# A recommender tower: the gram's code entered once at the start, twelve unused products ahead of the first table, weight loads moved behind the last tables

**Trace summary.** The page is one execution under the profiler, slowest core; times in us unless marked ns, Lnnn a source line. Parts: engine busy times, 40 slices in busy tenths (PEclk is TensorE's granted clock), DMA queues, the critical chain, the costliest instruction groups (busy, mean ns, idle before and its releaser), DMA issues.

```text
span 117.6 us, 3460 instructions
## 1 busy us (share of the span) xinstructions
PE 93.8 (80%) x1487; PEld 80.3 (68%) x1487; DVE 71.8 (61%) x85; ACT 64.3 (55%) x110; POOL 66.4 (56%) x70
## 2 busy tenths in 40 slices
PE   0019999999995599975629999999998899753993
PEld 0017788887772478855529999779996699553990
DVE  4099999999988999391067014895331934047021
ACT  5059799999929989948000564905820185101021
POOL 2077777777777677777777677677775000000000
PEclk9999999999999959997555999999999999999599
DMA  3999999899999999821112112212212000000000
GB/s 58 231 329 273 166 310 327 212 267 232 248 279 304 301 247 233 246 68 46 54 45 70 47 50 72 59 45 66 52 45 67 0 0 6 0 0 0 0 0 1
DMA packets 17246, 14.86 MB, mean 126 GB/s; under 512 B 2189, under 2 KB 14213, under 8 KB 17237
## 3 DMA queue, kind: packets, MB, share of 16 engines
q1 hardware_dynamic: 15077, 10.35, 34.4%
q0 software_dynamic: 2016, 4.13, 12.7%
q10 hardware_dynamic: 144, 0.26, 1.6%
HBM read 14.73 MB, written 0.00 MB: 125 GB/s over the span
## 4 chain that ended last, share of the span: by engine, by line
PE 58%; DMA 14%; ACT 10%; issue 9%; DVE 6%; SPq 1%; ACTq 0%
DMA tab<-in_tbl 14%; PE bank_h1a L286 14%; PE bank_gram L343 11%; PE bank_h1b L286 7%; PE bank_h1a L378 5%; PE bank_h1b L378 5%; PE bank_xt L301 4%; ACT distance L560 4%; PE bank_z L390 3%; PE bank_h L390 3%; DVE Zd L490 3%; ACT tab_hi L552 3%; ACT onehot L564 2%; DVE Zd L503 1%; PE bank_z L414 1%
## 5 line engine op out<-in xcount | busy, mean ns | idle before, releaser
L266 POOL DMA_INDIRECT emb<-in_tbl,ids_sb x63 | 65.7, 1042 | 23.0 <-issue 18.0
L466 DVE TENSOR_TENSOR onehot<-ids_bc,bank_gram 128x1536 fp32r<-128x1536 int32 (+1 forms) x18 | 29.1, 1661 | 3.7 <-DMA ids_bc<-in_ids_t 3.7
L286 PE MATMUL bank_h1a<-onehot,tab_hi 128*128 128x512 f32 (+3 forms) x48 | 13.8, 430 | 11.3 <-ACT tab_hi L552 8.4
L286 PEld LDWEIGHTS bank_h1a<-onehot,tab_hi 128*128 128x128 f32 (+1 forms) x48 | 9.1, 212 | 14.1 <-issue 9.7
L343 PE MATMUL bank_gram<-XT 128*27 128x27 f32 x1024 | 13.3, 203 | 4.3 <-issue 3.0
L560 ACT ACTIVATE distance<-ids_bc,neg_row_id 128x512 f32<-128x512 int32 (+2 forms) x25 | 15.9, 690 | 0.0
L343 PEld LDWEIGHTS bank_gram<-XT 128*27 128x27 f32 x1024 | 11.6, 116 | 6.2 <-issue 5.6
L552 ACT CAST tab_hi<-tab 128x1024 fp32r<-128x1024 f32 x11 | 11.5, 1048 | 6.8 <-DMA tab<-in_tbl 6.8
L490 DVE STREAM_TRANSPOSE Zd<-bank_gram 128x704 f32<-128x704 f32 x4 | 6.2, 1552 | 13.8 <-PE bank_gram L343 13.8
L480 DVE COPY XT<-bank_xt 128x512 f32<-128x512 f32 (+2 forms) x12 | 6.7, 554 | 12.9 <-PE bank_xt L301 12.9
L472 DVE TENSOR_TENSOR tab_lo<-tab,tab_hi 128x1024 fp32r<-128x1024 f32 x11 | 13.4, 1220 | 0.5 <-ACT tab_hi L552 0.5
(11 more groups left out here) (46 smaller groups left out, 107.9 us busy)
## 6 DMA issues: line engine op xcount, KB each, us to landing
tab<-in_tbl SPq DMA_DIRECT2D x11, 448.0 KB
ids_bc<-in_ids_t SPq DMA_DIRECT2D x10, 256.0 KB, 5.5
emb<-in_tbl,ids_sb POOLq DMA_INDIRECT x63, 3.4
w_sb<-in_w_pairs SPq DMA_DIRECT2D x1, 702.0 KB
tab<-in_tbl SPq DMA_DIRECT2D x11, 52.0 KB
w1d_sb<-in_w_dense SPq DMA_DIRECT2D x1, 512.0 KB, 6.4
w_sb<-in_w SPq DMA_DIRECT2D x1, 512.0 KB
ids_bc<-in_ids_t ACTq DMA_DIRECT2D x1, 256.0 KB, 5.0
```

Source lines behind the costliest of these rows:

```text
L266: pool.indirect_dma_start(out=emb[:, t % 2, slot, :], out_offset=None, in_=tables[f][:, :], in_offset=bass.IndirectOffsetOnAxis(ap=ids_sb[ ...
L286: last = nc.tensor.matmul(bank_h1[k % 2][:, columns(k)], part[0:rows_of(c), k % RING, c, :], onehot[0:rows_of(c), k % RING, c, columns(k)] ...
L466: nc.vector.tensor_tensor(onehot[0:P, k % RING, c:c + n, cols], ids.to_broadcast((P, n, size)), rows.to_broadcast((P, n, size)), ALU.is_eq ...
```

**Starting point.**

- time, median of 3 runs: 120.28 us (118.75 to 120.37)
- profiled execution: 119.44 us, span 117.6 us
- busy: PE 80%, VectorE 61%, ScalarE 55%, GpSimd 56%
- chain that ended last: PE 58%, DMA 14%, ScalarE 10%, issue 9%, VectorE 6%
- transfers: 14.86 MB; q1 (tables, ids, weights) 10.35 MB, q0 (gathers) 4.13 MB, q8 (instructions) 6 packets, 0.10 MB
- gathers: 63, each landing 3.4 us after its issue (median)
- eight products of a table, 49.69 us on: 2.00 us
- TensorE starts: 8.43 us; one-hot stage to 52.13 us

**Computes.**

```python
e = jnp.stack([tbl_f[ids[:, f]] for f in range(26)], axis=1)      # 512 x 26 x 128
combined = jnp.concatenate([dense[:, None, :], e], axis=1)        # 512 x 27 x 128
interactions = jnp.einsum('bfd,bgd->bfg', combined, combined)     # a gram of each sample
z = jnp.concatenate([dense, interactions[:, TRIU_I, TRIU_J]], axis=1)
h = jnp.concatenate([z, dense], axis=1)                           # 512 x 607
h = jnp.maximum(h @ W_top1 + b_top1, 0.0)                         # 512
h = jnp.maximum(h @ W_top2 + b_top2, 0.0)                         # 256
y = h @ W_top3                                                    # 512 x 1
```

**Patch.** Three things. The table loads: the first table's large transfer no longer waits until VectorE has zeroed the padding (the small one still does), and the three groups of weight loads follow tables 8, 9 and 10 instead of 4, 5 and 6. The program of TensorE: the gram's code is cut into two halves of 64 products, a branch from one to the other; in front of each half stands a short block, and TensorE passes through both at the start, on its way to the one-hot stage, which now stands behind the gram's code in the program. And twelve products of the identity with itself, into a bank that is overwritten later, run ahead of the first table.

```diff
+WARM_UP = 12
@@ def load_table(k):
-                if k == 0:
-                    sp.wait_ge(tab_padded, 1)
                 full = (CH - 1) * P
                 sp.dma_start(tab[:, k % RING, 0:CH - 1, :],
                              tables[PICKED[k]][0:full, :].rearrange("(c p) d -> p c d", p=P)).then_inc(tab_loaded[k], 16)
+                if k == 0:
+                    sp.wait_ge(tab_padded, 1)
                 sp.dma_start(tab[0:LAST, k % RING, CH - 1, :], tables[PICKED[k]][full:VOCAB, :]).then_inc(tab_loaded[k], 16)
@@
                 load_table(k)
                 if k == 3:
                     load_dense(1)
-                if 4 <= k < 7:
-                    load_weights(k - 4)
+                if k >= OH_TABLES - 3:
+                    load_weights(k - OH_TABLES + 3)
@@
-            def gram():
-                for i in range(P // QUADS):
+            def gram(first, end):
+                for i in range(first, end):
                     for s in range(QUADS):
                         b = s * ROWS + i
                         last = nc.tensor.matmul(bank_gram[s * ROWS:s * ROWS + SLOTS, i * ROWS:i * ROWS + SLOTS],
                                                 sample(b), sample(b), start=True, stop=True)
-                last.then_inc(gram_ready, 1)
+                if end == ROWS:
+                    last.then_inc(gram_ready, 1)
@@
-            pe.wait_ge(consts_ready, 2)
-            after = {1: 0, 2: 1, 3: 2, 4: 3, 5: 4, 6: 5}
-            for k in range(EARLY):
-                pick_rows(k)
-                if k in after:
-                    transpose_group(0, after[k])
-            transpose_group(1, 0)
-            wait_gram(0)
             pe_only = [mybir.EngineType.PE]
             tile_no = pe.alloc_register("tile_no")
             pe.reg_mov(tile_no, 0)
             pe.addr_align(256, max_nops=0)
-            pe.br("gram_of_tile")
+            pe.br("enter_first_block")
+            with nc.body("enter_first_block", valid_engines=pe_only):
+                pe.br("enter_second_block")
             with nc.body("gram_of_tile", valid_engines=pe_only):
-                gram()
+                gram(0, ROWS // 2)
+                pe.br("second_half_of_gram")
+            with nc.body("enter_second_block", valid_engines=pe_only):
+                pe.br("one_hot_stage")
+            with nc.body("second_half_of_gram", valid_engines=pe_only):
+                gram(ROWS // 2, ROWS)
                 pe.br_eq(tile_no, 0, "rest_0", "not_0")
...
+            with nc.body("one_hot_stage", valid_engines=pe_only):
+                pe.wait_ge(consts_ready, 2)
+                for _ in range(WARM_UP):
+                    nc.tensor.matmul(bank_xt[0][:, 0:P], ident[:, :], ident[:, :], start=True, stop=True)
+                after = {1: 0, 2: 1, 3: 2, 4: 3, 5: 4, 6: 5}
+                for k in range(EARLY):
+                    pick_rows(k)
+                    if k in after:
+                        transpose_group(0, after[k])
+                transpose_group(1, 0)
+                wait_gram(0)
+                pe.br("gram_of_tile")
             for t in range(TILES):
                 with nc.body(f"rest_{t}", valid_engines=pe_only):
                     after_gram(t)
```

**Estimate beforehand.** VectorE was taken to pace the kernel up to the first gram, then TensorE until the gathers bind. Savings of 3.5 + 1.6 + 0.7 + 1.6 = 7.4 us off 120.3 gave 112.9, predicted as 113.0 us, range 110.5 to 116.5.

**Effect.** New time over old: 0.9535, so faster.

The changed kernel takes 114.40 us (median of 4 runs, 113.16 to 115.3) against 119.53 us for the kernel before beside it: a ratio of 0.9535 with a 95% interval of 0.9403 to 0.9667, so 4.65% faster. Single runs of one kernel lie 2 to 4 us apart here; the ratios leave out disturbed runs and the medians do not, so a ratio and two medians need not agree to the per cent.

A forecast was written before the change was run, and what follows sets the result against it.

The forecast's parts named there:

- Table 6 no longer late, 3.5 us: One-hot stage: with weights behind the last tables, ScalarE's 2.1 us wait and 1.4 us of TensorE's slow low products go.
- VectorE sets the pace up to the gram: Before the first gram: VectorE's compares and splits run almost back to back and limit the stage; wait before table 6 0.30 us.
- Waits for code, 1.6 + 0.7 us: First gram: entry 0.5 and middle 1.1 us removed, plus a third (0.7) of the 2.1 us wait before the next stage.
- The clock, 1.6 of 3.4 us: First gram and table 9: at unslowed clock 2.36 instead of 4.13 and 2.8 instead of 4.45 us; 1.6 of 3.4 counted.
- The gathers as a floor: Later tiles: last gather issued at 89.27, landing 3.4 us later, 16.5 us more work; floor 109.5 in span, 112 in time.
- Twelve products: nothing: Before the first table: they make that table faster, but VectorE is then the limit, so 0 us counted.
- The way to the other side, early entries and refetched blocks: Entries delay TensorE some 4 us before table 0, gram's blocks are fetched again; gain eaten, 121 us; slower overall given 0.03.

**Why the prediction was right in its direction and too high in its sum.**

Main cause: the kernel became faster (119.53 to 114.40 us, ratio 0.9535) because TensorE no longer waits for its own code around the first gram, and because the weight loads no longer stand ahead of table 6. In the traces the gram's start to table 9 went from 7.32 to 4.02 us, the one-hot stage from 48.31 to 44.85 us. With the code's new place alone the kernel took 115.67 us beside 118.97 (ratio 0.978, 0.963 to 0.994) and showed the first of the two, 3.93 us. With the weights moved alone the stage also shrank, to 44.78 us, but the time did not move beyond its interval (ratio 0.999, 0.993 to 1.005): the gram then started while the weights were being moved, its wait for code in the middle grew from 1.05 to 3.25 us, and 9.62 us passed to table 9. So in the traces the weights' move pays only where that code has come before: with the code at its new place the stage was 47.11 us long with the weights as before and 44.85 with them moved. The times by themselves do not separate these two kernels, as their intervals meet (0.963 to 0.994, 0.940 to 0.967).

The forecast was 113.0 us (110.5 to 116.5), a sum of 7.4 us off 120.3; measured 114.40, within the range, with a gain of 5.1 us. That it came so close is partly luck: more was won than the sum had, and losses for which it had no term took the surplus and more. Point by point, in the profiled executions:

- **Table 6 no longer late, 3.5 us.** The size was right: from VectorE's first compare to the gram 3.46 us, of which about 0.2 is the entry of the gram, and 3.53 us with the weights moved alone. On TensorE the parts, forecast as 2.1 for the wait and 1.4 for slow products, came out at 1.92 (its work behind table 6's gap starts 33.76 us after the first compare before, 31.84 in the changed kernel) and 1.40 (3.42 and 2.02 us). But the forecast that VectorE sets the pace up to the gram holds for the changed kernel only, where it runs from table to table without a wait. Its own way to the last split ahead of the gram became only 1.35 us shorter (40.24 to 38.89). In the kernel before TensorE had fallen behind at table 6 and set the gram's start: its last low products began 3.63 us behind the start of that split, against 1.72 in the changed kernel. Nor is it shown that the slow products come of the late table: with the weights put back behind tables 4 to 6 ScalarE waited 1.94 us again, yet the eight low products behind it took 2.02 us, not 3.42.
- **Waits for code, 1.6 + 0.7 us.** Under-sized: 0.56 to 0.34 at the entry, 1.05 to 0 in the middle, 2.14 to 0.15 behind, 3.26 us in all. The step that failed was counting the last of them, the wait ahead of table 9, by a third: the code behind the gram's branch now stands right behind the one-hot stage, no packet of code moves between 45 and 62 us any more, and the wait goes nearly whole.
- **The clock, 1.6 of 3.4 us.** Right in size by luck. The 3.4 us were 1.65 of table 9 and 1.77 of the gram, and about half was counted. From table 9's first product to what follows it 2.93 instead of 4.29 us passed, at a granted clock of 1.00 instead of 0.66, so 1.36; but the gram without its wait took 3.87 instead of 4.13 us, so 0.26. The step that failed is taking the last gram's 2.36 us as what the clock would give the first: at a granted clock of 1.00 the first three grams of the changed kernel take 3.5 to 3.9 us, and the third gram of the kernel before already took 3.48 at that clock. What sets them is left open.
- **Nothing counted for the start.** This is the omission that cost most. The first compare began at 8.09 instead of 5.82 us, as the first ids landed 7.3 instead of 5.0 us after their issue; in the shorter execution profiled without the twelve products (span 112.0 us) it began at 7.31. The prediction saw the early code only as a delay of TensorE, and left out that the ids on which VectorE waits could come later.
- **Nothing counted for weights that land late.** In the profiled execution VectorE's spreading of the first gram waited for the last weights; from table 9 to the pairs about 1.0 us went that way. With VectorE's wait moved to its first use of a bias the spread followed the gram by 0.36 us. Two other kernels with the wait unmoved (one without the early entries, one without the twelve products) lost nothing there, so it is a cost of some executions.
- **The gathers as a floor.** They did not bind: the last is issued at 89.48 us, and TensorE comes to transposing its rows at 97.04 without having waited.
- **Twelve products: nothing.** Right in the time: without them the kernel took 113.99 us, ratio 0.954 against 0.9535. The reason given was half right: the first table's products did run faster behind them (3.76 instead of 5.45 us), but started later, as TensorE was still at the twelve when the table's high part was ready; it ended that table at 17.00 us instead of 15.58.
- **The way to the other side, early entries and refetched blocks.** Neither came. TensorE's first product started at 8.88 instead of 8.43 us, not 4 us later, and no packet of code moved beside the first gram. The entries themselves do nothing that the trace shows: with TensorE sent straight to the one-hot stage, all code at the same place, the gram ran through in 3.87 us and table 9 followed after 0.15 us, as with them.

So of the terms, 3.24 + 3.26 + 1.62 = 8.1 us were won in the trace, more than forecast, and 2.27 + 0.97 + 0.67 = 3.9 given back, none of it forecast: 4.2 us remain between the two spans. The 0.67 lies between the first and the last gram and shows in all profiled kernels with either part of the change (0.6 to 1.4 us). In the changed kernel most of it is in the third tile, where VectorE's spreading starts 4.14 us behind the gram's first product (82.34 to 86.48) instead of 3.53 (87.15 to 90.68); its cause is open.

That the early code causes the late start is likely, not shown. The first compare came at 5.82 and 5.41 us in the two kernels with no code transfer between 3 and 5 us, at 6.42 with one, and at 7.12 to 8.35 in the five with two; each kernel has one profile. The new order of the table loads is not needed for it: 7.12 came with the old order. But the kernel made to move the code behind the ids still moved one packet ahead of them, and was some 3 us slower by the ratios (0.981 against 0.954), with TensorE itself beginning at 12.16 us. A start with the code held back entirely, and TensorE not late, was not tried.

**What to carry to other kernels.**

When an engine sits idle for "issue" at a branch, look when the instruction queue moves packets: here a packet 2 to 3 us ahead of the end of each idle stretch named the wait, and laying the code ahead of the stage that runs first removed it, without any extra branch into it. Before moving loads later to free an early stage, look what small transfers will then meet them: with the weights moved alone, the wait for code in the gram's middle was 3.25 us where it had been 1.05. Count what an early transfer may take from the first input that everything waits for: here the pacing engine started 1.3 to 2.5 us later in the five kernels that moved two packets of code early, and with it the whole chain. And before counting an engine as the one that sets the pace, look which one ends the stage: here VectorE was busy almost throughout, and TensorE, behind it since one late table, started the gram.

**What the runs showed that I had not expected.**

- The same wait for code in the gram's middle took 1.05 us in the kernel before, at a DMA share of 0.22 over gram and waits, and 3.25 us where the gram began at a share of 0.94. That the data moved beside it lengthens it is likely, not shown.
- The gram's code seems to stay on the chip once moved: the later grams start without such a wait, and 7 packets (0.11 MB) serve the whole changed program, where the kernel before moved 6.
- The same 256 products of the gram in the trace take 3.5 to 3.9 us in the first three tiles of the changed kernel and 2.36 us in the last, all at a granted clock of 1.00; in the last one no other engine and no transfer was busy.
